# A feed-forward product as Strassen block products, with token sums formed in place and stores issued by ScalarE

## What was changed

The FFN product is computed by block products. Tokens are taken in pairs of tiles, features and outputs in halves, and for each pair and each of two output blocks `s` of 512 there are seven products of 8 feature blocks with 512 outputs, in place of eight: `P1` and `P2` on plain halves of the even tile, `P4` on a half of the odd tile, and `P6`, `P5`, `P7`, `P3` on sums of halves of the two tiles. The weights of the products are single blocks (`B11`, `B21`, `B22`) or sums of blocks (`T1` to `T4`). Sums of weights are made in PSUM, where the matmuls of several one-hot rows accumulate (a "chain" of "links"): after each link ScalarE copies the hi part and VectorE subtracts it for the lo part. Sums of tokens are formed on VectorE and ScalarE, and overwrite the loaded tiles. `P1` and the negated `P4` are parked in DRAM and come back as the start value of `P6` and as an addend of `P7`; ScalarE writes the bias or the parked product into a PSUM bank ahead of the matmuls. The steps are unrolled. The stores of outputs and of parked products are issued by ScalarE, the loads by SyncE. A pair of scale constants is smaller. The core of the diff, with the common indentation taken away:

```diff
+NP = T // 2
+STEPS = []
+for s in range(2):
+    for g in (0, 4):
+        STEPS += [(s, "P1", p) for p in range(g, g + 4)] + [(s, "P2", p) for p in range(g, g + 4)]
+for s in range(2):
+    STEPS += [(s, "P4", p) for p in range(NP)]
+NR = len(STEPS)
+for p in range(NP):
+    for s in range(2):
+        STEPS += [(s, "P6", p), (s, "P5", p), (s, "P7", p), (s, "P3", p)]
+NS = len(STEPS)
+NUMBER = {step: n for n, step in enumerate(STEPS)}
+OPERAND = {"P1": "B11", "P2": "B21", "P4": "T4", "P6": "T2", "P5": "T1", "P7": "T3", "P3": "B22"}
+SUM = {"P6": (0, 0), "P3": (0, 1), "P7": (1, 0), "P5": (1, 1)}
...
+def bank(n):
+    s, name, p = STEPS[n]
+    if name in ("P1", "P2"):
+        return p % 4
+    if name == "P4":
+        return 2 + p % 2
+    return s * 2 + (name in ("P5", "P3")) + p % 2 * 4
...
+def chain(n, k, parts):
+    late = n >= 32
+    b = 4 + (chains[late] % 2 if late else chains[late] % 4)
+    chains[late] += 1
+    for i, (half, obs, sign, to, free) in enumerate(parts):
+        link = Link(n, k, half * 8 + k, [(ob, half * 8 + k) for ob in obs], sign, to, free, i == 0, b)
...
+        LINKS[n].append(link)
+def after(s, name, p=NP - 1):
+    return NUMBER[(s, name, p)] + 1
+for n in range(NR):
+    for k in range(8):
+        if n == 5 + k // 2:
+            chain(n, k, [(0, [1], 1, "B11'", 0)])
+        if n == 9 + k // 2:
+            chain(n, k, [(1, [1], 1, "B21'", 0)])
+        if n == 13 + 2 * k:
+            chain(n, k, [(0, [2, 0], 0, "T1", 0), (1, [2], 1, "T2", 0), (1, [0], -1, "T4", 0)])
+        if n == 16 + 2 * k:
+            chain(n, k, [(0, [3, 1], 0, "T1'", after(0, "P2")), (1, [3], 1, "T2'", after(0, "P1")),
+                         (1, [1], -1, "T4'", 0)])
+        if n == 32 + k:
+            chain(n, k, [(1, [2], 1, "B22", after(1, "P2")), (0, [2], -1, "T3", after(1, "P1"))])
+        if n == 40 + k:
+            chain(n, k, [(1, [3], 1, "B22'", after(0, "P4")), (0, [3], -1, "T3'", 0)])
...
+def formed(n):
+    p, i = (0, n - 39) if n < NR else ((n - NR) // 8 + 1, (n - NR) % 8 - 1)
+    return (p, i // 2) if p < NP and i >= 0 and i % 2 == 0 and i // 2 < pieces(p) else None
...
+    def load_set(p):
+        for t in range(2):
+            sp.dma_start(sum_set[p % 2][:, t * 2 * D:(t + 1) * 2 * D],
+                         xT_half[2 * p + t + 1]).then_inc(set_loaded[p % 2], 16)
...
-    def store(t, n_out, blocks):
-        for n, ob in enumerate(blocks):
-            sp.wait_ge(out_ready, n_out + n + 1)
-            sp.dma_start(out_v[t.t][:, ob * NB:(ob + 1) * NB], xo[t.odd][:, n * NB:(n + 1) * NB]).then_inc(out_stored[t.odd], 16)
...
+    def set_bank(n):
+        s, name, p = STEPS[n]
+        scale = wunit
...
+        else:
+            act.wait_ge(park_loaded[2 * s], 16 * (p + 1))
+            row, scale = parked[2 * s], 1.0
+        bank_read(act, n)
+        nc.scalar.activation(ps[:, bank(n), :], row, ACT.Copy, scale=scale).then_inc(bank_set, 1)
+    def copy_out(n):
+        s, name, p = STEPS[n]
+        act.wait_ge(y_done, n + 1)
+        if name in ("P1", "P4"):
+            i = PARKS.index(n)
+            wait(act, park_stored[i % 2], 16 * (i // 2))
+            dst = to_park[i % 2]
+        else:
+            before = (s, "P3" if name == "P6" else "P7", p - 1)
+            if before in NUMBER:
+                act.wait_ge(y_read, BY_DVE.index(NUMBER[before]) + 1)
+            else:
+                act.wait_ge(link_built, len(UNITS))
+            dst = (u2 if name == "P6" else p5)[s]
+        nc.scalar.activation(dst, ps[:, bank(n), :], ACT.Copy,
+                             scale=-1.0 if name == "P4" else 1.0).then_inc(y_copied, 1)
+    def store_out(j):
+        n, t, ob = OUTPUTS[j]
+        i, uses = xo_slot(j)
+        act.wait_ge(out_ready, j + 1)
+        act.dma_start(out_v[t][:, ob * NB:(ob + 1) * NB], xo[i]).then_inc(out_stored[i], 16)
+    def store_park(n):
+        s, name, p = STEPS[n]
+        i = PARKS.index(n)
+        act.wait_ge(y_copied, BY_ACT.index(n) + 1)
+        dst = (p1_dram if name == "P1" else n4_dram)[s, p]
+        act.dma_start(dst, to_park[i % 2]).then_inc(park_stored[i % 2], 16)
+    def drain_w_hi(link):
+        act.wait_ge(link_built, link.u + 1)
+        wait(act, y_done, link.free)
+        nc.scalar.activation(W[link.to][:, link.k, 0, :], ps[:, link.bank, :], ACT.Copy).then_inc(w_hi, 1)
+    def sums_to_hi(p, h):
+        out = sum_set[p % 2].rearrange("q (t v k m) -> q t v k m", t=2, v=2, k=2)
+        act.wait_ge(sum_step, 4 * (first_piece(p) + h) + 4)
+        for i in range(4):
+            nc.scalar.activation(out[:, i // 2, 0, i % 2, piece_cols(p, h)], whole[p][i],
+                                 ACT.Copy).then_inc(sums_hi, 1)
...
+    for n in range(NS):
+        if n > 0 and n - 1 in BY_ACT:
+            copy_out(n - 1)
+        if n > 0 and n - 1 in PARKS:
+            store_park(n - 1)
+        if n == 3:
+            act.wait_ge(soft_shifted, 1)
+            nc.scalar.activation(sm[0], sm[1], ACT.Exp).then_inc(soft_exp, 1)
+        if n + 2 in SETS and n >= 2 and n + 2 not in (NR, NR + 1):
+            set_bank(n + 2)
+        for link in LINKS[n]:
+            if link.to is not None:
+                drain_w_hi(link)
+        if n == NR - 1:
+            set_bank(NR)
+            set_bank(NR + 1)
+        if split(n):
+            sums_to_hi(*split(n))
+        for j in outputs(n - 2):
+            store_out(j)
...
-    def y_block(xin, w, bank, before_k=None):
-        for k in range(KT):
-            if before_k is not None:
-                before_k(k)
-            pe.matmul(ps[:, bank, :], xin[:, 0, k, :], w(k, 0), start=(k == 0), stop=False)
-            pe.matmul(ps[:, bank, :], xin[:, 0, k, :], w(k, 1), start=False, stop=False)
-            mm = pe.matmul(ps[:, bank, :], xin[:, 1, k, :], w(k, 0), start=False, stop=(k == KT - 1))
...
+    def build_link(link):
+        pe.wait_ge(hot_ready, link.u + 1)
+        if link.first:
+            wait(pe, w_lo, bank_free(link))
+        elif UNITS[link.u - 1].to is not None:
+            pe.wait_ge(w_lo, UNITS[link.u - 1].e)
+        for v, cb in ((0, cbh), (1, cbl)):
+            for e in range(2):
+                mm = pe.matmul(ps[e * SUB:(e + 1) * SUB, link.bank, :], cb[:, 2 * link.books + e, :],
+                               hot[link.u % 4][:, e * NB:(e + 1) * NB], start=(link.first and v == 0),
+                               stop=(v == 1), skip_group_check=True)
+        mm.then_inc(link_built, 1)
+    def y_step(n, at):
+        s, name, p = STEPS[n]
+        if n in SETS:
+            pe.wait_ge(bank_set, SETS.index(n) + 1)
+        else:
+            bank_read(pe, n)
+        if name in SUM:
+            t, half = SUM[name]
+            pe.wait_ge(sums_lo, 4 * first_piece(p + 1))
+            parts = sum_set[p % 2].rearrange("q (t v h k m) -> q t h k v m", t=2, v=2, h=2, k=8)
+            x = [parts[:, t, half, k] for k in range(8)]
+        else:
+            i = OP_SLOT[n]
+            pe.wait_ge(op_loaded[i], 16 * OP_SLOT[:n + 1].count(i))
+            parts = ops[i].rearrange("q (v k m) -> q k v m", v=2, k=8)
+            x = [parts[:, k] for k in range(8)]
+        w = W[weights(n)]
+        for k in range(8):
+            if p % 4 == 0:
+                wait(pe, w_lo, w_part_ready(n, k))
+            for i, (v, u) in enumerate(((0, 0), (0, 1), (1, 0))):
+                if 3 * k + i in at:
+                    at[3 * k + i]()
+                mm = pe.matmul(ps[:, bank(n), :], x[k][:, v, :], w[:, k, u, :],
+                               start=(name == "P4" and k == 0 and i == 0),
+                               stop=(k == 7 and i == 2), skip_group_check=True)
         mm.then_inc(y_done, 1)
...
+    WHERE = {0: (), 1: (12,), 2: (7, 17), 3: (4, 11, 18)}
+    for n in range(NS):
+        if n == 4:
+            pe.wait_ge(score_kept, T)
+        at = {m: (lambda link=link: build_link(link)) for m, link in zip(WHERE[len(LINKS[n])], LINKS[n])}
+        if n == 1:
+            at[15] = lambda: turns(0)
+        if n == 2:
+            at[0] = lambda: turns(2)
+            at[14] = lambda: score(Tile(15))
+        y_step(n, at)
...
+    def make_hot(link):
+        dst = hot[link.u % 4]
+        wait(dve, link_built, link.u - 3)
+        for slot, uses, user in link.slots:
+            dve.wait_ge(code_loaded[slot], 16 * (uses + 1))
+        first = code[link.slots[0][0]]
+        if len(link.codes) == 2:
+            nc.vector.tensor_scalar(dst, first, lane, None, ALU.is_equal).then_inc(code_apart, 1)
+            dve.wait_ge(code_apart, link.apart)
+            nc.vector.scalar_tensor_tensor(dst, code[link.slots[1][0]], lane, dst,
+                                           ALU.is_equal, ALU.subtract).then_inc(hot_ready, 1)
+        elif link.sign < 0:
+            nc.vector.tensor_scalar(dst, first, lane, -1.0, ALU.is_equal, ALU.mult).then_inc(hot_ready, 1)
+        else:
```

(291 more changed lines are left out.)

238 lines of the change are left out of this document (131 added, 107 removed).

## The program it belongs to

```python
x = x + xattn(_layernorm(x), ctx)             # (2, 1024, 2048) @ (2, 2048, 2048)

def ffn(x2, codebooks, bias, ln_weight, codes, centroids):   # x2: (2048, 2048), normalised
    cw = _expand(centroids, codebooks)        # 32 centroids of 2048 features
    dots = x2 @ cw.T                          # 2048 x 32 scores
    dots = (dots - mean(dots)) * rsqrt(var(dots) + 1e-05) * ln_weight
    m = softmax(dots) > 0.5
    qmask, cmask = any(m, axis=-1), any(m, axis=0)
    W = _expand(codes, codebooks)             # 2048 outputs x 2048 features, 32 books of 128 x 64
    y = x2 @ W.T + bias
    return y * (qmask[:, None] & repeat(cmask, 64)[None, :])

x = x + ffn(_layernorm(x), ...)
```

## The kernel as it stood

| | before |
|---|---|
| time, median of 3 runs | 1070.64 us |
| span of the profiled execution (its own time is not listed) | 1066.5 us |
| TensorE matmul (PE) busy | 993.0 us, 93% of the span |
| VectorE (DVE) busy | 446.2 us, 42% |
| ScalarE (ACT) busy | 238.2 us, 22% |
| DMA | 162.35 MB, mean 152 GB/s |
| FFN matmuls, first to last start | 358.2 to 1060.5 us |
| mean granted TensorE clock | 0.990 of full speed |

### One profiled run, no edit

The page is one execution under the profiler, slowest core; times in us unless marked ns, Lnnn a source line. Parts: engine busy times, 40 slices in busy tenths (PEclk is TensorE's granted clock), DMA queues, the critical chain, the costliest instruction groups (busy, mean ns, idle before and its releaser), DMA issues.

```text
span 1066.5 us, 13534 instructions
## 1 busy us (share of the span) xinstructions
PE 993.0 (93%) x5312; PEld 457.4 (43%) x5312; DVE 446.2 (42%) x694; ACT 238.2 (22%) x242; POOL 54.1 (5%) x159
## 2 busy tenths in 40 slices
PE   0558999888999998999999999999999999999998
PEld 0214454444555543333344444444444444444443
DVE  2997786786765473344312121212212121221212
ACT  1774444574454223333310000000000000000000
POOL 1011101221111010000000000000000000000000
PEclk9969999999999999999999999999999999999999
DMA  8997878736548254444453222122222212222200
GB/s 246 335 321 232 309 272 298 252 125 230 199 159 285 98 212 173 157 157 158 157 153 134 99 88 89 44 84 98 88 98 90 91 40 84 98 88 98 93 25 30
DMA packets 42891, 162.35 MB, mean 152 GB/s; under 512 B 4944, under 2 KB 6224, under 8 KB 36432
## 3 DMA queue, kind: packets, MB, share of 16 engines
q1 hardware_dynamic: 42864, 161.98, 44.4%
HBM read 111.56 MB, written 50.40 MB: 152 GB/s over the span
## 4 chain that ended last, share of the span: by engine, by line
PE 74%; DVE 10%; DMA 8%; issue 5%; ACT 1%; SPq 1%; POOL 1%; DVEq 0%; ACTq 0%; POOLq 0%
PE ps L796 20%; PE ps L798 20%; PE ps L797 20%; PE ps L666 9%; DMA r_ctx<-in_ctx 5%; PE ps L721 3%; DVE r_x L890 2%; DVE r_big L880 2%; PE ps L650 1%; DVE stats L893 1%; DVE r_xT L902 1%; ACT r_big L551 1%; DMA r_x<-in_L_ffn_codebooks 1%; DMA x2T_spill<-r_xT 1%; DMA r_ctx<-x2T_spill 1%
## 5 line engine op out<-in xcount | busy, mean ns | idle before, releaser
L796 PE MATMUL ps<-r_big,r_ctx 128*128 128x512 f16 x768 | 291.1, 379 | 0.0
L797 PE MATMUL ps<-r_big,r_ctx 128*128 128x512 f16 x768 | 291.1, 379 | 0.0
L798 PE MATMUL ps<-r_big,r_ctx 128*128 128x512 f16 x768 | 291.1, 379 | 0.0
L666 PE MATMUL ps<-r_big,r_q1T 128*128 128x512 f16 x1024 | 237.2, 384 | 5.5 <-ACT r_big L551 3.8
L1085 DVE SCALAR_TENSOR_TENSOR r_x<-ps,sv,r_x 128x512 f32<-128x512 f32 x64 | 48.0, 750 | 415.7 <-PE ps L798 412.8
L666 PEld LDWEIGHTS ps<-r_big,r_q1T 128*128 128x128 f16 x1024 | 98.4, 99 | 119.6 <-issue 7.6
L797 PEld LDWEIGHTS ps<-r_big,r_ctx 128*128 128x128 f16 x768 | 75.1, 98 | 90.7
L796 PEld LDWEIGHTS ps<-r_big,r_ctx 128*128 128x128 f16 x768 | 75.1, 98 | 90.6
L798 PEld LDWEIGHTS ps<-r_big,r_ctx 128*128 128x128 f16 x768 | 75.1, 98 | 90.6
L796 PE MATMUL ps<-w,r_ctx 128*128 128x512 f16 x256 | 98.2, 383 | 4.1 <-DMA r_ctx<-x2T_spill 4.1
L797 PE MATMUL ps<-w,r_ctx 128*128 128x512 f16 x256 | 97.5, 381 | 0.0
(11 more groups left out here) (102 smaller groups left out, 573.5 us busy)
## 6 DMA issues: line engine op xcount, KB each, us to landing
r_ctx<-x2T_spill SPq DMA_DIRECT2D x32, 1024.0 KB, 6.0
r_ctx<-in_ctx SPq DMA_DIRECT2D x24, 1024.0 KB, 9.2
r_x<-in_x SPq DMA_DIRECT2D x32, 512.0 KB, 4.8
x_spill<-r_x SPq DMA_DIRECT2D x32, 512.0 KB, 5.4
x2T_spill<-r_xT SPq DMA_DIRECT2D x16, 1024.0 KB, 6.5
out<-r_x SPq DMA_DIRECT2D x64, 256.0 KB, 2.6
r_x<-x_spill SPq DMA_DIRECT2D x16, 768.0 KB, 5.1
r_xT<-in_ctx SPq DMA_DIRECT2D x4, 1024.0 KB, 8.8
```

Source lines behind the costliest of these rows:

```text
L666: return pe.matmul(ps[:, n, :], lhs[:, k, :, e], q2[:, k, e, n * NB:(n + 1) * NB], start=(k == 0 and e == 0), stop=(k == KP - 1 and e == 1))
L796: pe.matmul(ps[:, bank, :], xin[:, 0, k, :], w(k, 0), start=(k == 0), stop=False)
L797: pe.matmul(ps[:, bank, :], xin[:, 0, k, :], w(k, 1), start=False, stop=False)
L798: mm = pe.matmul(ps[:, bank, :], xin[:, 1, k, :], w(k, 0), start=False, stop=(k == KT - 1))
```

## Timing with the edit

The edit saved 3.1% of the run time.

The kernel after the change takes 1037.56 us, the median of 4 runs (1033.93 to 1040.12), against 1070.52 us for the kernel before on the same chip: a ratio of 0.9686, 95% interval 0.9664 to 0.9709. The profiled execution took 1033.93 us with a span of 1032.0 us. The runs of the kernel after lie 0.6% apart, those of the kernel before 0.06% (0.4% in the seven runs taken with the experiments).

The account below looks back on a forecast made before the run. TensorE was taken to bound the kernel where the change acts. From 1070.6 us, a net 51 us (82.8 saved, 31.7 for builds) came off and 15 us of waits went on: 1034.6, predicted 1035 us, range 1019 to 1053.

Parts of the forecast that it names:

- The 384 matmuls: FFN products: seven block products in place of eight remove 384 matmuls at 0.216 us, worth 82.8 us, all on the path.
- The 48 more builds: Weight sums: 96 one-hot builds instead of 48, at 0.66 us of TensorE each, cost 31.7 us.
- The sums of tokens hidden in the last stage: Last stage: a pair of tiles needs some 30 us of VectorE in 41 us of TensorE, so its sums should be hidden.
- The strongest way to the other side: Eight pairs each wait 8 us for token sums, giving about 1099 us; slower by over 0.2% had 0.07.
- 15 us of waits: Time given back as waits: 13 us in steps with three builds and 2 us on the first builds.
- Steps with three builds: Sixteen steps where the next build in a bank waits for hi copy and lo subtraction: 0.8 us each, 13 us in all.
- The first builds: The first weight builds wait for the masks: 2 us.
- VectorE's load in such a step: In a three-build step, one-hots, a second pass, drains and an output after P2: about 6.5 of 7.2 us.

## Looking back

### Why the prediction came out right

The change made the kernel faster because a Strassen scheme, seven block products in place of eight, takes 2688 product matmuls where there were 3072, and TensorE was the bound and stays it. It does them in 112 steps of one block product, 24 matmuls, each; 96 builds of weights, of four small matmuls each, stand among the first 48 steps. When the eighth product was put back, the last stage grew by 82.7 us and the kernel took 1116.8 us, slower than before the change. The forecast was 1035 us and the measured time 1037.6.

**The 384 matmuls, forecast at 82.8 us, all on the path.** Right: 82.7 us in the run with eight products. The price came from 0.216 us between starts in the trace of before, and the last 64 steps after run at 5.18 us for 24, the same 0.216. The Trainium skill ("TensorE: Matmul & The Clock Gate", Wait — 56ns, not 53.3ns?) gives 215.7 ns start to start for 512 columns at the full clock; the trace agrees, with 5.18 us for 24.

**The 48 more builds, forecast at 31.7 us.** Right: steps with two builds take 6.50 us and steps without 5.18, 0.66 us a build, as before the change. No run left the builds out.

**The sums of tokens hidden in the last stage.** Right: VectorE is busy 205 of 331.7 us there, and TensorE has no gap over 0.2 us. The strongest way to the other side, each pair of tiles waiting 8 us for its sums, did not come: 64 steps took 64 x 5.18 us.

**15 us of waits.** Nearly right in its sum, by luck, and wrong in its parts. This is the term that was mis-sized, and the waits for codes were not in it:

- Steps with three builds were given 0.8 us each, 13 us in all. Most of them cost 0.37 us, two 0.64, one 0.24 and two nothing: 5.7 us in all. The chain was the one described (hi copy, lo subtraction, and a two-code one-hot between them), but it fits better into the gap of seven products than was said. VectorE's load in such a step was put at 6.5 us, with 0.75 for the second pass of the two-code one-hot; that pass took 1.29, so the load is about 7.0 of the 7.16 us that the products and builds take. With the one-hot moved one place later, steps in which VectorE writes no output fell to the bare 7.16 us, five of those with one rose from 7.53 to 8.02, and the kernel took 1035.1 us.
- The first builds were given 2 us for the masks; the sixth of the 112 steps, which has the first two builds, lost 4.9: TensorE stood idle for 3.2, and the rest is the lower clock (0.85 granted over the step).
- Waits for codes were not foreseen. They cost some 13.5 us in the kernel as it was changed, 6.5 of them in a single step (number 30, counted from 0). From step 28 on the operand buffers are three and not four, so the load of an operand has to wait for the product just running, and SyncE, which takes its instructions in order, holds the code loads behind it. With the code loads put first, and nothing else changed, the kernel took 1021.3 us and the waits were gone. What the drop to three buffers alone costs was not measured; one of the waits, 1.3 us, came before it.

So these waits are about 24 us (5.7 + 4.9 + 13.5), and one for an operand load, in the fourth step, adds 1.9. The kernel before had some 8 us beyond its products and builds in the same stage (205.6 - 768 x 0.216 - 48 x 0.66): 2.6 us of transposes and scores, which the kernel after has too, and 5.4 us that fell away, 4.1 of them one wait for an operand load. The stage before and that wait:

```profile
358.20:563.80 205.60, 201.51 (x1009) 80.85 (x1008) 81.14 (x124) 58.83 (x102) 4.50 (x6) 0.99 0.48 162
...
L796 PE MATMUL ps<-w,r_ctx 128*128 128x512 f16 x66 | 25.6, 387 | 4.1 <-DMA r_ctx<-x2T_spill 4.1
```

The difference is some 20 us where 15 were forecast. The builds had been put 7.3 us too high, the masks 2.9 too low, and 13.5 for the codes, 1.9 for the operand and the 5.4 that fell away had been left out. That these misses so nearly cancelled is luck and not a sound estimate.

The profiled run also started its first product 3.4 us earlier (354.8 for 358.2 us); in the profiled runs of the four experiments, whose code is the same up to there, it started at 355.8 to 357.4, so up to 2.6 us of it can be scatter between executions.

In one line, for the spans: -82.8 + 31.7 + 20.3 of waits - 3.4 for the earlier start = -34.2 us, and the span went from 1066.5 to 1032.0 us, -34.5. (The medians differ by 33.0.)

**The stores on ScalarE**, which the change also brought, were given no price. They brought no gain: with them issued by SyncE again the kernel took 1031.3 us against 1037.6, so they cost some 5 us, for a reason that stays open.

### What to carry to other kernels

When a kernel's last stage is a row of matmuls without gaps, price a change by the matmuls it removes and adds, from the distance between starts in the trace, and put the effort into what the change adds around it. An engine that issues loads in order delays each load by every wait that stands ahead of it: write down, for each load on the path, which wait precedes it in the program, above all where a buffer count drops. Putting one kind of load ahead of another was worth 13.5 us of span here, where the whole rewrite had gained 34.5.

### What the runs showed of the hardware

In one step a wait for data cost TensorE more than its length. In step 30 of the kernel after (counted from 0), TensorE stood idle for 3.7 us (13.60 less 9.89 busy), waiting for codes, and the granted clock of that step was 0.75: for a while it stood at the lower of its two levels, 1.2 GHz, where seven matmuls took 3.10 us, 0.44 each in place of 0.22. In the same step of the kernel with the code loads first the granted clock was 1.00. Of the 6.5 us that the step lost, 3.7 are the idle time; the lower clock accounts for the rest, some 2.7 us. An idle time of about this size did not always lower the clock: in the sixth step TensorE stood idle for 3.2 us in the kernel after (11.43 us, granted clock 0.85) and for 3.0 us in the kernel with the code loads first (9.58 us, granted clock 1.00).

The two-code one-hot was the other surprise: the same 1024 columns from 8-bit codes took VectorE 0.75 us with one scalar compare and 1.29 us where a second operand was subtracted in the same instruction.
